# Columns of eight embedding tables from one-hot products on TensorE instead of gathers

## The chip, the cores and the metric

The kernel runs on one core of a Trainium2 chip. The metric is device microseconds (us) of one execution. Three runs of the kernel before took 315.02, 317.05 and 318.4 us, a median of 317.05. The engines are PE (TensorE: matrix products, with PEld for its weight loads), DVE (VectorE), ACT (ScalarE), POOL (GpSimd, which issues the gathers) and SP (SyncE, which issues plain transfers).

## The reference

For each of 512 samples, one row of 256 numbers is taken from each of 32 tables by `ids`. The products of all pairs of these 32 rows (496 of them), with 16 dense inputs behind them, pass through three dense layers.

```
e = jnp.stack([tbl_0[ids[:, 0]], tbl_1[ids[:, 1]], ..., tbl_31[ids[:, 31]]], axis=1)   # 512 x 32 x 256
dots = jnp.einsum('bnd,bmd->bnm', e, e)
z = dots[:, iu, ju]                                  # upper triangle, 496 numbers
h = jnp.concatenate([z, dense_ctx], axis=1)          # 512 inputs
h = jnp.maximum(h @ W_top1 + b_top1, 0.0)            # 512
h = jnp.maximum(h @ W_top2 + b_top2, 0.0)            # 256
y = h @ W_top3
```

All numbers are float32. Eighteen tables have 1000 rows, ten have 1250 and four have 12500.

## The kernel before

Every engine runs a program of its own, written out in order, and the engines wait for each other on semaphores. The samples go in 32 units (`u`) of 16 samples; 16 samples by 32 tables are 512 rows, four parts (`g`) of 128.

- **POOL** gathers one part by one indirect transfer (128 rows of 1 KB, L201) into a ring of 8 units (`RING`). From unit 8 on it first waits until PE has transposed the unit that lay in that place of the ring. Two parts of unit 30 are not gathered: SP loads their 256 rows one by one (L181, L182), behind its loads of the weights.
- **PE** in iteration `u` transposes part 0 of unit `u` (two products with the identity, L372), does `gram(u - 1)`, the pair products of the unit before (32 calls per unit, L389), then transposes parts 1 to 3 of unit `u`, and signals `transposed`. Before iterations 9, 17, 25 and 29 end, it also runs the three dense layers of the samples that are complete (layer 1 L408, layers 2 and 3 L447, L455). The last two batches use other forms (L420, L434).
- **DVE and ACT** each copy half of the transposed unit out of PSUM into `embT` (L164, 512 columns each); `gram(u)` waits for both. After every fourth unit they spread the pair products into the layout of layer 1 (L158), and they clip the layers' outputs.

The order of PE's work is thus fixed by the program. What comes early or late is decided by three waits: PE for the copies (L164), the copies for the transposes, POOL for `transposed`.

## Time and profile before

| | |
|---|---|
| runs | 315.02, 317.05, 318.4 us |
| profiled execution, own time | 317.69 us |
| its span, first to last instruction | 315.9 us |
| PE, PEld busy | 186.6 us (59%), 151.3 us (48%) |
| POOL busy | 119.8 us (38%) |
| DVE, ACT busy | 51.3 us (16%), 47.5 us (15%) |
| granted TensorE clock, mean | 0.689 of full speed |

The profiled execution's own time is 1.8 us more than its span. Shares are means over the span, and the kernel has three stretches: up to about 55 us POOL gathers the first units and PE does little; up to about 245 us each unit takes several us; after that POOL has nothing left to do, and the dense layers make the end. "issue" as the cause of an idle time means that the engine waited for nothing that the profile shows.

### The profile page before, as it was taken

To read this page: it belongs to the slowest core of one execution; us is meant where nothing else is said; L and a number is where in the kernel's file an instruction comes from. 1 tells how busy PE (TensorE), PEld (TensorE's weight loads), DVE (VectorE), ACT (ScalarE), POOL (GpSimd) and SP (SyncE) were. 2 spreads that over 40 slices of the span, in tenths; PEclk is the share of its full clock that TensorE was granted. 3 is DMA by queue.
4 is the path that set the end of the run, shared out by engine and by line. 5 is a ranking of instruction groups with operands and counts; after the bars stand their busy time and mean duration, and the time that the engine had idled before them with its cause. 6 is when DMAs were issued, how large, how long until landed. Compare 5 with 4: busy or idle time off the path is not lost.

```text
span 315.9 us, 6922 instructions
## 1 busy us (share of the span) xinstructions
PE 186.6 (59%) x2760; PEld 151.3 (48%) x2760; DVE 51.3 (16%) x143; ACT 47.5 (15%) x143; POOL 119.8 (38%) x131
## 2 busy tenths in 40 slices
PE   1410002555555549755555549856576698699897
PEld 0200001444444439534444439634444597699675
DVE  3000000001300130200300030201310303401531
ACT  0200000001200120100300030101210302301531
POOL 5777771444444440444444440444465000000000
PEclk9999999855555557965555556965556589755777
DMA  2873331222222220222222220132222100000000
GB/s 47 287 266 104 110 103 34 72 68 70 71 68 70 69 70 2 63 78 68 72 69 70 70 69 4 51 82 71 66 68 72 32 0 2 4 0 0 2 2 2
DMA packets 8515, 19.99 MB, mean 63 GB/s; under 512 B 2882, under 2 KB 3266, under 8 KB 8484
## 3 DMA queue, kind: packets, MB, share of 16 engines
q0 software_dynamic: 6048, 16.52, 18.1%
q1 hardware_dynamic: 2004, 3.03, 2.9%
q8 instruction: 22, 0.36, 0.5%
q14 instruction: 9, 0.07, 0.1%
q10 hardware_dynamic: 432, 0.00, 0.1%
HBM read 19.54 MB, written 0.00 MB: 62 GB/s over the span
## 4 chain that ended last, share of the span: by engine, by line
PE 52%; issue 35%; DVE 11%; ACT 1%; ACTq 0%
PE gram_ps L389 21%; PE mlp_ps L408 14%; PE embT_ps L372 10%; DVE embT L164 6%; DVE dots L158 5%; PE mlp_ps L447 4%; PE embT_ps L420 1%; PE embT_ps L447 1%; PE mlp_ps L420 1%; PE mlp_ps L455 1%; DVE h2T L333 1%; ACTq L209 0%; ACT L164 0%; PE mlp_ps L434 0%; PE embT_ps L434 0%
## 5 line engine op out<-in xcount | busy, mean ns | idle before, releaser
L201 POOL DMA_INDIRECT emb<-in_tables,rows x126 | 119.3, 947 | 124.4 <-PE embT_ps L372 91.4
L389 PE MATMUL gram_ps<-embT 128*32 128x32 f32 x2048 | 64.3, 233 | 113.5 <-issue 93.0
L389 PEld LDWEIGHTS gram_ps<-embT 128*32 128x32 f32 x2048 | 46.8, 140 | 137.9 <-issue 106.9
L372 PE MATMUL embT_ps<-ident,emb 128*128 128x128 f32 x252 | 57.0, 386 | 13.3 <-DMA emb<-in_tables,rows 8.9
L372 PEld LDWEIGHTS embT_ps<-ident,emb 128*128 128x128 f32 x252 | 42.6, 199 | 18.8 <-issue 11.1
L164 DVE COPY embT<-embT_ps 128x512 f32<-128x512 f32 x32 | 22.1, 691 | 150.6 <-PE embT_ps L372 143.7
L164 ACT ACTIVATE embT<-embT_ps 128x512 f32<-128x512 f32 x32 | 19.1, 598 | 160.3 <-PE embT_ps L372 160.1
L408 PE MATMUL mlp_ps<-dots,w 128*128 128x128 f32 (+1 forms) x256 | 43.0, 351 | 0.0
L408 PEld LDWEIGHTS mlp_ps<-dots,w 128*128 128x128 f32 x256 | 42.3, 264 | 0.3
L158 DVE COPY dots<-gram_ps 32x112 f32<-32x112 f32 (+5 forms) x80 | 20.9, 261 | 39.7 <-PE gram_ps L389 38.7
L158 ACT ACTIVATE dots<-gram_ps 32x112 f32<-32x112 f32 (+5 forms) x80 | 19.4, 243 | 39.8 <-PE gram_ps L389 39.0
L447 PE MATMUL mlp_ps<-h1T,w 128*128 128x128 f32 (+2 forms) x80 | 12.7, 324 | 0.0
L447 PEld LDWEIGHTS mlp_ps<-h1T,w 128*128 128x128 f32 x80 | 12.3, 243 | 0.0
L326 DVE TENSOR_SCALAR h1T<-mlp_ps,b 128x128 f32<-128x128 f32 (+2 forms) x10 | 2.7, 313 | 55.8 <-PE mlp_ps L408 54.9
L234 ACT ACTIVATE h1T<-mlp_ps,b 128x128 f32<-128x128 f32 (+2 forms) x10 | 2.9, 338 | 39.3 <-PE mlp_ps L408 38.5
L455 PE MATMUL mlp_ps<-h2T,w 128*1 128x128 f32 (+2 forms) x20 | 3.4, 269 | 0.5
L420 PE MATMUL embT_ps<-w,dots 128*32 128x256 f32 x32 | 3.6, 634 | 0.0
L164 ACT ACT_TABLE_LOAD x1 | 1.3, 1283 | 11.7 <-issue 11.7
L333 DVE TENSOR_SCALAR h2T<-mlp_ps,b 128x128 f32<-128x128 f32 (+2 forms) x5 | 1.6, 317 | 7.5 <-PE mlp_ps L447 7.5
L252 ACT ACTIVATE y_sb<-mlp_ps 1x64 f32<-1x64 f32 (+1 forms) x8 | 1.4, 204 | 7.7 <-PE mlp_ps L455 7.7
L455 PEld LDWEIGHTS mlp_ps<-h2T,w 128*1 128x1 f32 x20 | 1.0, 88 | 2.7 <-DVE h2T L333 1.6
L420 PEld LDWEIGHTS embT_ps<-w,dots 128*32 128x32 f32 x32 | 1.4, 169 | 1.4 <-issue 1.4
(32 smaller groups left out, 22.1 us busy)
## 6 DMA issues: line engine op xcount, KB each, us to landing
emb_single<-in_tables SPq DMA_DIRECT2D x256, 1.0 KB
w<-in_w SPq DMA_DIRECT2D x8, 256.0 KB
emb<-in_tables,rows POOLq DMA_INDIRECT x126
w<-in_w SPq DMA_DIRECT2D x1, 512.0 KB
ids_sb<-in_ids SPq DMA_DIRECT2D x1, 68.0 KB, 2.1
dots<-in_dense_t SPq DMA_DIRECT2D x1, 64.0 KB
w<-in_w ACTq DMA_DIRECT2D x1, 1.0 KB, 1.9
b<-in_b ACTq DMA_DIRECT2D x1, 2.0 KB, 1.8
```

Source lines behind the costliest of these rows:

```text
L158: return copy(dst, src.rearrange("i g j -> i j g"), *args)
L164: return copy(dst, src, *args)
L201: pool.indirect_dma_start(emb[:, u % RING, g, :], None, tables, bass.IndirectOffsetOnAxis(rows[:, g, u:u + 1], 0),).then_inc(emb_here[u % ...
L234: last = act.activation(h1T[:, m, 0:UNIT * BATCHES[b][1]], h1_ps(b, m), ACT.Relu, bias=b1[:, m:m + 1])
L326: last = dve.tensor_scalar(h1T[:, m, 0:UNIT * BATCHES[b][1]], h1_ps(b, m), b1[:, m:m + 1], 0.0, ALU.add, ALU.max)
L333: dve.tensor_scalar(h2T[:, 1, 0:n], h2_ps(b, 1), b2[:, 1:2], 0.0, ALU.add, ALU.max).then_inc(h2_dve, 1)
L372: last = pe.transpose(embT_ps[u % 2][c][:, g, :], src[:, P * c:P * (c + 1)], ident[:, :])
L389: last = pe.matmul(gram_ps[k % 2][FIELDS * t:FIELDS * (t + 1), slot, :], e, e, start=(c == 0), stop=(c == CHUNKS - 1))
L408: last = pe.matmul(h1_ps(b, m), w1[:, j, P * m:P * (m + 1)], dots[:, j, columns(b)], start=(j == 0), stop=(j == JO - 1))
L420: last = pe.matmul(part_ps(b, h)[FIELDS * t:FIELDS * (t + 1), :], dots[:, j + t, columns(b)], w1[:, j + t, half * h:half * (h + 1)], start ...
L447: last = pe.matmul(h2_ps(b, m), w2[:, c, P * m:P * (m + 1)], h1T[:, c, 0:n], start=(c == 0), stop=(c == M1 - 1))
L455: last = pe.matmul(y_ps(b, 0, n), w3[:, c:c + 1], h2T[:, c, 0:n], start=(c == 0), stop=(c == M2 - 1))
```

## The change

Eight of the 1000-row tables (`PICKED`) are placed last in the order of the tables, so that they are exactly part 3 of every unit. For samples 256 to 511 (units 16 to 31) this part is no longer gathered nor transposed. Its columns are made by products instead:

- SP loads each picked table whole (1000 rows, 125 partitions by 8 rows, 1 MB), three ahead of the weights, five between the row loads.
- ACT rounds a table to a shorter float format (`high`, float32r), DVE subtracts to get the rest (`low`, float32r).
- DVE makes eight one-hot matrices per table (125 rows by 256 samples, one for each of the 8 rows that lie in a partition).
- PE multiplies: per table and half of the 256 columns 8 x 2 products (`high`, `low`) into one PSUM bank. `pick(f, 0)` stands behind `gram(u - 1)`, `pick(f, 1)` behind the transposes of iteration `u`, for u = 2 to 8 and 10.
- DVE and ACT copy the result to `pickedT`, and DVE copies 16 samples of it into `embT` in each of units 16 to 31.

With these go three smaller edits: the ring has 6 units instead of 8, SP loads one part of unit 30 by rows instead of two (128 rows instead of 256), and the weights of layer 1 are rearranged on the host for the new order of the tables.

```diff
-RING = 8
+RING = 6
+PICKED = (20, 22, 23, 25, 26, 28, 30, 31)
+ROWS_EACH = 8
+PICKED_UNIT = 16
+PICK_AT = {u: f for f, u in enumerate((2, 3, 4, 5, 6, 7, 8, 10))}
+PICKS_UNTIL = (7, 8, 8, 8, 8, 8)
+RAW = 3
+SPLIT = 2
-SINGLE = [(UNITS - 2, 0), (UNITS - 2, 1)]
+SINGLE = [(UNITS - 2, 0)]
+def gathered_parts(u):
+    return PARTS if u < PICKED_UNIT else PARTS - 1
...
+            def load_table(f):
+                if f >= RAW:
+                    sp.wait_ge(high_done, f - RAW + 1)
+                    sp.wait_ge(low_done, f - RAW + 1)
+                sp.dma_start(raw[0:TABLE_P, f % RAW, :, :], picked_tables[f]).then_inc(raw_here[f % RAW], 16)
+
             sp.dma_start(ids_sb[:, :], ids).then_inc(ids_here, 16)
+            sp.dma_start(slot_row[:, :], slot_rows).then_inc(slot_row_here, 16)
+            sp.dma_start(picked_sb[:, :, :], picked_ids.partition_broadcast(P)).then_inc(picked_here, 16)
...
+            for f in range(RAW):
+                load_table(f)
...
             for i in range(0, SINGLE_ROWS, AT_ONCE):
+                if i // AT_ONCE + RAW < len(PICKED):
+                    load_table(i // AT_ONCE + RAW)
...
-                for g in range(PARTS):
+                for g in range(gathered_parts(u)):
...
+            split_table(0)
             for u in range(UNITS):
                 take_embT(u)
+                if u in PICK_AT:
+                    if PICK_AT[u] + 1 < len(PICKED):
+                        split_table(PICK_AT[u] + 1)
+                    take_pick(PICK_AT[u])
...
+                last = evict(dve.tensor_copy, u, 0)
+                if u >= PICKED_UNIT:
+                    at = UNIT * (u - PICKED_UNIT)
+                    last = dve.tensor_copy(embT[:, u % HELD, :, :, FIELDS - len(PICKED):],
+                                           pickedT[:, :, at:at + UNIT, :])
+                last.then_inc(embT_dve, 1)
+            def split_table(f):
+                if f >= SPLIT:
+                    dve.wait_ge(pick_done, CHUNKS * (f - SPLIT + 1))
+                dve.wait_ge(high_done, f + 1)
+                at = slice(0, TABLE_P)
+                dve.tensor_tensor(low[at, f % SPLIT, :, :], raw[at, f % RAW, :, :],
+                                  high[at, f % SPLIT, :, :].bitcast(fp32), ALU.subtract).then_inc(low_done, 1)
+            def one_hots(f):
+                if f >= 1:
+                    dve.wait_ge(pick_done, CHUNKS * f)
+                for s in range(ROWS_EACH):
+                    dve.tensor_scalar(onehot[0:TABLE_P, s, :], picked_sb[0:TABLE_P, f, :],
+                                      float(PICKED_ROWS - 1), slot_row[0:TABLE_P, s:s + 1],
+                                      ALU.min, ALU.is_equal).then_inc(onehot_done, 1)
...
+            def pick(f, c):
+                if c == 0:
+                    pe.wait_ge(low_done, f + 1)
+                if f >= 1:
+                    pe.wait_ge((pick_dve, pick_act)[c], f)
+                if f == PICKS_UNTIL[0] and c == 0:
+                    pe.wait_ge(y_ready, 1)
+                for s in range(ROWS_EACH):
+                    if c == 0:
+                        pe.wait_ge(onehot_done, ROWS_EACH * f + s + 1)
+                    for n, part in enumerate((high, low)):
+                        last = pe.matmul(pick_ps(c), part[0:TABLE_P, f % SPLIT, s, P * c:P * (c + 1)],
+                                         onehot[0:TABLE_P, s, :],
+                                         start=(s == 0 and n == 0), stop=(s == ROWS_EACH - 1 and n == 1))
+                last.then_inc(pick_done, 1)
...
                 transposes(u, (0,))
                 gram(u - 1)
+                if u in PICK_AT:
+                    pick(PICK_AT[u], 0)
...
-                transposes(u, (1, 2, 3))
+                transposes(u, range(1, gathered_parts(u)))
+                if u in PICK_AT:
+                    pick(PICK_AT[u], 1)
```

PE, iteration 4, before (line, operation, written tile and read tiles, shape, waits; `emb_here4_1` is the arrival of part 1 of unit 4):

```order
L372 MATMUL embT_ps00<-ident,emb 128x128 [waits emb_here4_0,embT_act,embT_dve]
L372 MATMUL embT_ps01<-ident,emb 128x128
L389 MATMUL gram_ps0<-embT 32x32 [waits embT_act,embT_dve]
L389 MATMUL gram_ps0<-embT 32x32 x31
L372 MATMUL embT_ps00<-ident,emb 128x128 [waits emb_here4_1]
...
L372 MATMUL embT_ps00<-ident,emb 128x128 [waits emb_here4_3]
```

The same iteration of the change (L499 is `gram`, L516 `pick`, L482 the transposes; the rows left out repeat the pair above them):

```order
L499 MATMUL gram_ps0<-embT 32x32 x31
L516 MATMUL mlp_ps0<-onehot,high 128x256 [waits onehot_done,pick_dve,low_done]
L516 MATMUL mlp_ps0<-onehot,low 128x256
L516 MATMUL mlp_ps0<-onehot,high 128x256 [waits onehot_done]
...
L482 MATMUL embT_ps00<-ident,emb 128x128 [waits emb_here4_1]
...
L482 MATMUL embT_ps00<-ident,emb 128x128 [waits emb_here4_3]
...
L516 MATMUL mlp_ps1<-onehot,high 128x256 [waits pick_act]
```

Sixteen products now stand between the pair products and the transposes that end the iteration, and sixteen more between these and the next iteration.

DVE, from the copy of unit 3 on, before:

```order
L164 COPY embT<-embT_ps 128x4x16x8 [waits gram_done,transposed]
L158 COPY dots<-gram_ps 32x7x16 [waits gram_done]
L158 COPY dots<-gram_ps 32x8x16 x3
...
L164 COPY embT<-embT_ps 128x4x16x8 [waits gram_done,transposed] x4
L158 COPY dots<-gram_ps 32x7x16 [waits gram_done]
```

and in the change, from the copy of unit 4 on (L209 takes the product out of PSUM, L396 is `split_table`, L404 `one_hots`):

```order
L203 COPY embT<-embT_ps 128x4x16x8 [waits gram_done,transposed]
L209 COPY pickedT<-mlp_ps 128x256 [waits pick_done]
L396 TENSOR_TENSOR low<-raw,high 125x2048 [waits high_done,pick_done]
L404 TENSOR_SCALAR onehot<-picked_sb,slot_row 125x256 [waits pick_done]
L404 TENSOR_SCALAR onehot<-picked_sb,slot_row 125x256 x7
```

Where DVE went from copy to copy, ten instructions now lie between two of them in seven iterations.

POOL, the gathers from the start on, before:

```order
L191 ISA [waits ident_zeroed]
L191 AFFINE_SELECT ident<-ident 128x128
L201 DMA emb<-in_tables,rows 128x256 [waits rows_ready] x4
L201 DMA emb<-in_tables,rows 128x256 x28
L201 DMA emb<-in_tables,rows 128x256 [waits transposed]
L201 DMA emb<-in_tables,rows 128x256 x3
```

and in the change (below the dots, from unit 16 on):

```order
L258 DMA emb<-in_tables,rows 128x256 [waits rows_ready] x4
L258 DMA emb<-in_tables,rows 128x256 x20
L258 DMA emb<-in_tables,rows 128x256 [waits transposed]
L258 DMA emb<-in_tables,rows 128x256 x3
...
L258 DMA emb<-in_tables,rows 128x256 [waits transposed]
L258 DMA emb<-in_tables,rows 128x256 x2
```

POOL waits for the first time behind 24 gathers instead of 32, and has 111 to issue instead of 126.

## Rows read from the trace of the kernel before

**Rows 1.** Page: busy tenths of 40 slices (POOL, clock); chain by engine.

```profile
POOL 5777771444444440444444440444465000000000
PEclk9999999855555557965555556965556589755777
...
PE 52%; issue 35%; DVE 11%; ACT 1%; ACTq 0%
```

**Rows 2.** Waits: who waited for whom, us in total, times, longest.

```profile
PE gram_ps L389 <- issue: 93.0, 109, 2.6
POOL emb L201 <- PE embT_ps L372: 91.4, 23, 12.1
```

**Rows 3.** Timeline 0 to 56: start, us, engine, line, what, [idle before].

```profile
3.44 1.10 POOL L201 DMA_INDIRECT emb<-in_tables,rows  x1 [1.91 <-DVE rows L286]
3.69 0.41 DVE L290 TENSOR_TENSOR single_low<-single_sb 1x256 int32<-1x256 int32 x1
...
13.63 42.43 SPq L182 DMA_DIRECT2D emb_single<-in_tables  x17
...
47.38 0.95 POOL L201 DMA_INDIRECT emb<-in_tables,rows  x1 [0.30 <-issue]
...
54.11 0.37 PE L389 MATMUL gram_ps<-embT 128*32 128x32 f32 x7 [0.50 <-issue]
...
55.99 0.69 DVE L164 COPY embT<-embT_ps 128x512 f32<-128x512 f32 x1 [43.54 <-PE embT_ps L372]
```

**Rows 4.** Timeline 140 to 165: one unit, from unit 11's copy.

```profile
143.61 0.69 DVE L164 COPY embT<-embT_ps 128x512 f32<-128x512 f32 x1 [7.22 <-PE embT_ps L372]
143.84 0.95 POOL L201 DMA_INDIRECT emb<-in_tables,rows  x1 [3.22 <-PE embT_ps L372]
144.35 1.19 PE L389 MATMUL gram_ps<-embT 128*32 128x32 f32 x44 [0.36 <-DVE embT L164]
...
147.60 0.95 POOL L201 DMA_INDIRECT emb<-in_tables,rows  x1 [0.30 <-issue]
...
149.60 0.43 PE L389 MATMUL gram_ps<-embT 128*32 128x32 f32 x11 [1.16 <-issue]
...
149.96 1.97 PE L372 MATMUL embT_ps<-ident,emb 128*128 128x128 f32 x8
```

**Rows 5.** Timeline 114 to 262: copies of units 10, 15, 18, 21, 22, 23, 25; last row load.

```profile
135.69 0.69 DVE L164 COPY embT<-embT_ps 128x512 f32<-128x512 f32 x1 [5.25 <-PE embT_ps L372]
...
175.27 0.69 DVE L164 COPY embT<-embT_ps 128x512 f32<-128x512 f32 x1 [7.19 <-PE embT_ps L372]
...
198.04 0.64 SPq L182 DMA_DIRECT2D emb_single<-in_tables  x2
...
207.09 0.69 DVE L164 COPY embT<-embT_ps 128x512 f32<-128x512 f32 x1 [5.02 <-PE embT_ps L372]
...
229.21 0.69 DVE L164 COPY embT<-embT_ps 128x512 f32<-128x512 f32 x1 [5.53 <-PE embT_ps L372]
...
235.42 0.69 DVE L164 COPY embT<-embT_ps 128x512 f32<-128x512 f32 x1 [5.52 <-PE embT_ps L372]
...
240.32 0.69 DVE L164 COPY embT<-embT_ps 128x512 f32<-128x512 f32 x1 [4.21 <-PE embT_ps L372]
...
261.22 0.69 DVE L164 COPY embT<-embT_ps 128x512 f32<-128x512 f32 x1
```

**Rows 6.** Lines by form: shapes, count | busy us, mean ns | idle before.

```profile
L164 ACT ACTIVATE embT<-embT_ps 128x512 f32<-128x512 f32 x32 | 19.1, 598 | 160.3 <-PE embT_ps L372 160.1
...
L326 DVE TENSOR_SCALAR h1T<-mlp_ps,b 128x128 f32<-128x128 f32 x6 | 1.8, 346 | 39.9 <-PE mlp_ps L408 39.9
...
L229 ACT ACTIVATE part_sb<-mlp_ps 128x256 f32<-128x256 f32 x1 | 0.4, 384 | 0.0
```

**Rows 7.** Two stretches, L420 alone: PE busy (records), PEld busy, granted clock, DMA, GB/s.

```profile
298.12:299.90 1.78, 1.78 (x32) 0.94 (x25) 1.00 0.00 0
306.53:310.10 3.57, 3.57 (x32) 1.32 (x32) 0.50 0.02 5
```

More of the change, by code:

```diff
@@ L19 @@
 SLOTS = UNIT // STRIPS
-RING = 8
+RING = 6
 HELD = 3
 TABLE_ROWS = 80500
+PICKED = (20, 22, 23, 25, 26, 28, 30, 31)
+PICKED_ROWS = 1000
+ROWS_EACH = 8
+TABLE_P = PICKED_ROWS // ROWS_EACH
+ORDER = [f for f in range(FIELDS) if f not in PICKED] + list(PICKED)
+PICKED_UNIT = 16
+PICKED_FROM = UNIT * PICKED_UNIT
+PICKED_N = SAMPLES - PICKED_FROM
+PICK_AT = {u: f for f, u in enumerate((2, 3, 4, 5, 6, 7, 8, 10))}
+PICKS_UNTIL = (7, 8, 8, 8, 8, 8)
+RAW = 3
+SPLIT = 2
 SPREADS = [(4 * n, 4) for n in range(7)] + [(28, 2), (30, 1), (31, 1)]
@@ L67, in build_program @@
         emb_single = sbuf("emb_single", [P, len(SINGLE), DIM])
+        picked_sb = sbuf("picked_sb", [P, len(PICKED), PICKED_N], int32)
+        slot_row = sbuf("slot_row", [P, ROWS_EACH])
+        raw = sbuf("raw", [P, RAW, ROWS_EACH, DIM])
+        high = sbuf("high", [P, SPLIT, ROWS_EACH, DIM], fp32r)
+        low = sbuf("low", [P, SPLIT, ROWS_EACH, DIM], fp32r)
+        onehot = sbuf("onehot", [P, ROWS_EACH, PICKED_N], fp32r)
+        pickedT = sbuf("pickedT", [P, CHUNKS, PICKED_N, len(PICKED)])
         embT = sbuf("embT", [P, HELD, CHUNKS, UNIT, FIELDS])
@@ L98, in build_program @@
         rows_ready = sem("rows_ready")
+        picked_here = sem("picked_here")
+        slot_row_here = sem("slot_row_here")
+        raw_here = [sem(f"raw_here{r}") for r in range(RAW)]
+        high_done = sem("high_done")
+        low_done = sem("low_done")
+        onehot_done = sem("onehot_done")
+        pick_done = sem("pick_done")
+        pick_dve = sem("pick_dve")
+        pick_act = sem("pick_act")
         single_clamped = sem("single_clamped")
@@ L217, in take_embT, with take_pick @@
                 evict(act.activation, u, 1, ACT.Copy).then_inc(embT_act, 1)
+            def split_table(f):
+                act.wait_ge(raw_here[f % RAW], 16 * (f // RAW + 1))
+                if f >= SPLIT:
+                    act.wait_ge(pick_done, CHUNKS * (f - SPLIT + 1))
+                act.activation(high[0:TABLE_P, f % SPLIT, :, :], raw[0:TABLE_P, f % RAW, :, :],
+                               ACT.Copy).then_inc(high_done, 1)
+            def take_pick(f):
+                act.wait_ge(pick_done, CHUNKS * f + 2)
+                evict_pick(act.activation, f, 1, ACT.Copy).then_inc(pick_act, 1)
             def place_dots(k):
@@ L334, in clip_h2 @@
                                   ALU.add, ALU.max).then_inc(h2_dve, 1)
+            dve.wait_ge(slot_row_here, 16)
+            dve.wait_ge(picked_here, 16)
+            one_hots(0)
+            split_table(0)
             for u in range(UNITS):
                 take_embT(u)
+                if u in PICK_AT:
+                    take_pick(PICK_AT[u])
+                    if PICK_AT[u] + 1 < len(PICKED):
+                        split_table(PICK_AT[u] + 1)
+                        one_hots(PICK_AT[u] + 1)
                 if u in (9, 17, 25):
@@ L373, in transposes @@
                                             ident[:, :])
-                if parts[-1] == PARTS - 1:
+                if parts[-1] == gathered_parts(u) - 1:
                     last.then_inc(transposed, 1)
@@ L486, in _ @@
             gather_strips(4)
-            transposes(u, (2, 3))
+            transposes(u, (2,))
             gram(u)
@@ L503 @@
     tables = [a[f"tbl_{f}"] for f in range(FIELDS)]
-    ids_in = a["ids"]
-    heights = np.array([t.shape[0] for t in tables])
+    ids_in = a["ids"][:, ORDER]
+    heights = np.array([tables[f].shape[0] for f in ORDER])
+    assert all(tables[f].shape[0] == PICKED_ROWS for f in PICKED)
+    picked_ids = a["ids"][PICKED_FROM:, PICKED].T.reshape(-1)
     ids = ids_in.reshape(UNITS, UNIT, PARTS, JO).transpose(1, 3, 2, 0).reshape(P, PARTS, UNITS)
@@ L514 @@
     w1 = np.zeros((STRIPS, FIELDS, JO, HIDDEN1), a["W_top1"].dtype)
-    first, second = np.triu_indices(FIELDS, 1)
+    place = np.argsort(ORDER)
+    pair = place[np.stack(np.triu_indices(FIELDS, 1))]
+    first, second = pair.min(axis=0), pair.max(axis=0)
     w1[second // JO, first, second % JO] = a["W_top1"][:len(first)]
@@ L528 @@
     arrays = {
-        "tables": np.concatenate(tables, axis=0),
+        "tables": np.concatenate([tables[f] for f in ORDER], axis=0),
         "ids": np.concatenate([ids.reshape(P, -1), last_row, first_row], axis=1).astype(ids_in.dtype),
         "single_ids": single.astype(ids_in.dtype),
+        "picked_ids": picked_ids,
+        "slot_rows": np.arange(P * ROWS_EACH).reshape(P, ROWS_EACH).astype(np.float32),
         "dense_t": dense,
@@ L543 @@
     y = nc.dram_tensor("y", (SAMPLES, 1), mybir.dt.float32, kind="ExternalOutput").ap()
-    build_program(nc, t["tables"], t["ids"], t["single_ids"], t["dense_t"], t["w1"], t["b1"], t["w2"],
-                  t["b2"], t["w3"], y)
+    first_row = int(heights[:-len(PICKED)].sum())
+    picked_tables = [t["tables"][first_row + PICKED_ROWS * n:first_row + PICKED_ROWS * (n + 1), :].rearrange(
+        "(p s) d -> p s d", s=ROWS_EACH) for n in range(len(PICKED))]
+    build_program(nc, t["tables"], t["ids"], t["single_ids"], t["picked_ids"], t["slot_rows"], picked_tables,
+                  t["dense_t"], t["w1"], t["b1"], t["w2"], t["b2"], t["w3"], y)
     r = run_bass_kernel_spmd(nc, [{f"in_{name}": x for name, x in arrays.items()}], core_ids=[0])
```

21 lines of the change are left out of this document (17 added, 4 removed).

## The prediction

> **What bounds the kernel now.** I read the page first. By the chain of waits PE holds 52% of the end and "issue" 35%, in which PE waited for nothing that the profile shows; the slices show that this falls where POOL is busy, up to about 245 us, and that TensorE runs there mostly at the lower of its two clock levels [rows 1]. The list of waits names both sides: 93.0 us of PE standing before pair products for "issue", and 91.4 us of POOL waiting for PE's transposes, 23 times [rows 2]. So the two take turns. One unit of the timeline shows how [rows 4]. Unit 11's copy starts at 143.61 and POOL's first gather at 143.84. PE begins the pair products at 144.35, runs 44 at once, then gets a few instructions through now and then until 149.60, two microseconds after the start of the fourth gather (147.60). Only then come the last 11 products and, at 149.96, the transposes that let POOL go again. The stand thus ends 149.60 - 143.61 = 6.0 us after the copy, and the next unit's copy follows 1.9 us later: 7.9 us per unit (143.61 - 135.69 = 7.92) [rows 4, 5].
>
> Two more rows belong to this. At the start POOL issues 36 gathers without a wait (units 0 to 8), from 3.44 to 47.38, one per 43.94 / 35 = 1.255 us; the pair products of unit 0 only come free at 54.11, 6.7 us behind the last gather's start, and unit 1's copy is at 55.99 [rows 3]. And the stand is longer while SP loads single rows, which it also does only slowly beside the gathers (17 in 42.43 us [rows 3]): four units cost 175.27 - 143.61 = 31.7 us, 7.9 each, but four units after the last row load (198.04) cost 235.42 - 207.09 = 28.3, 7.1 each [rows 4, 5]. From about 261 us on, the 25th copy, the dense layers and unhindered units make the end.
>
> **What the change does, part by part.** I count from copy to copy, E(u) being the copy of unit u.
>
> Start. The ring of 6 lets 24 + 4 = 28 gathers go first. The last starts at 3.44 + 27 x 1.255 = 37.3; with the same 6.7 us PE is free at 44.1; with 1.9 us for transposes and 0.5 for pair products that ran ahead before, E(1) is 46.5 instead of 55.99: **-9.5 us**. ACT's rounding and DVE's first eight one-hot matrices and subtraction now stand ahead of unit 0's copy, but the stand covers them: they would have to end after about 40 us to count, and the 1 MB table that they need is issued at about 9 us. If that cover fails, the start gains nothing.
>
 A group of 16 costs 2.7 us (1.8 to 7.1). `pick(f, 1)` lies behind the transposes, where the stand begins; POOL's gathers cover it, and it pushes some pair products behind the stand (0.5 us). `pick(f, 0)` lies behind the stand, in the open. An iteration with products: 6.0 stand + 0.5 pair products + 2.7 + 1.1 transposes (they took 1.6 at the lower level [rows 4]) = **10.3 us** instead of 7.9.
>
> DVE and ACT in such an iteration: ACT's own copy 0.6, then the rounding of 2048 elements. ACT's rows give 598 - 384 = 214 ns for 256 elements more [rows 6], so 598 + 1536 x 0.836 = 1.9 us, ending at 2.5. DVE's slope is (691 - 346) / 384 = 0.9 ns, from its copy of 512 columns [rows 4] and its scalar operation on 128 [rows 6]: the subtraction takes 0.69 + 1536 x 0.0009 = 2.1 us, to 4.6; eight one-hot matrices of 256 elements 0.46 each, 3.7, to 8.3; the last two products and the transposes 1.5 more: 9.8. So this chain is just under PE's 10.3 and is the floor: faster products would only gain 0.5 us.
>
> Eight iterations have a `pick(f, 0)` in the open: 8 x (10.3 - 7.9) = **+19 us** (floor 8 x 1.9 = +15; with 7.1 us per group 8 x 6.8 = +54).
>
> Fewer gathers, E(10) to E(25) and a little beyond. That stretch is 261.22 - 135.69 = 125.5 us [rows 5]. In twelve iterations four gathers become three; unit 30's go from two to two and unit 31's from four to three, but the shorter ring moves these two units' gathers, five in all, behind two iterations that had none. Price of one gather: 1.255 us by POOL's spacing [rows 3], or (6.21 - 4.90) / 2 = 0.65 us, from 229.21 to 235.42 with four gathers and from there to 240.32 with two [rows 5]. I take 1.0: 12 for the twelve iterations, nothing for the two between, less 2.6 for the five late ones (partly beside a dense layer): -9.4. SP is quiet earlier, with 128 rows instead of 256: six iterations at 0.8 us, -5. From unit 16 on two transposes less (0.2 us each at the lower level) but a further small copy on DVE ahead of `gram`: -1.5 in all. Together **-16 us** (-8 with gathers at 0.65 and SP as now; -22 with 1.255).
>
> Sum: -9.5 + 19 - 16 = -6.5 on the profiled execution's 317.69, 311.2. That execution lies 0.6 us above the median of 317.05, so I say 311.
>
> Weights: the table loads stand ahead of them on SP's queue, but layer 1 first needs them in iteration 9, past 100 us; nothing. Row loads end before unit 30 by far; nothing.
>
> One row against a rule: a subtraction-like DVE instruction with two SBUF inputs ran from 3.69 to 4.10, inside a gather of POOL from 3.44 to 4.54, and neither held the other up by its length [rows 3]. The Trainium skill, page "SBUF — State Buffer", section "Who interferes with whom", says that such an instruction contends with a GpSimd instruction that reads SBUF, and that DVE in a 2-port mode makes the other block fully. By the row the sum stays 311; by the rule it is the second rival.
>
> **The rivals.** *The products cost a whole float32 pass.* For it: no row shows the new format, and their stationary side is 128 columns of four bytes as before. With the mean of both clock levels, 0.335 us, a group is 5.4 us, an iteration 13.0, eight of them +41 instead of +19: 333 us, slower. It decides from 0.22 us per product, where the gain of 6.5 is used up. Against it: the split into two parts would then buy nothing over one float32 product.
>
> *DVE holds up POOL.* The subtraction begins about 2.5 us after the copy and falls on the third and fourth gathers. If these wait for its 2.1 us, the stand ends at 8 instead of 6 and the iteration takes 12.2: 7 x 1.9 = 13 us more, 324, slower. For it: seven such subtractions and sixty-four one-hot operations stand beside gathers where DVE was idle before. Against it: the row above.
>
> *The stand shrinks.* SP issues little in iterations 2 to 5, and the products keep PE at the higher clock level. Iterations at 8.8, under the floor if one-hot matrices run faster than their slope, give 8 x 0.9 = +7: about 300 us.
>
> *The gathers bound less than I count.* If PE's own chain of copy, pair products and transposes is what most of the later units cost (as in 235.42 to 240.32), the late stretch gives -10, and the sum is 317: no change.
>
> **The numbers.** Forecast 0.42 (304 to 318), whole pass 0.13, DVE against POOL 0.17, shorter stand 0.13, gathers bound less 0.15. I predict 311 us. The range of 301 to 328 takes in half of the shorter stand and nearly all of the DVE case and leaves out most of the whole-pass case. About 1% is what a measurement here can tell from no change (314 to 320): faster 0.34 + 0.13 + 0.03 = 0.50, same 0.08 + 0.12 = 0.20, slower 0.30.
>
> **What would show it.** E(1) near 46 us; copies 10 us apart from unit 2 to 8 and near 6 from unit 11 on; a product of 0.11 at the higher and 0.22 us at the lower level; gathers still 1.25 us apart beside the subtraction; SP's last row load before 170 us. I am wrong if E(1) is past 50, if pick iterations take over 11 us, or if later units stay above 7 us.

## The result: 7% faster, three times the forecast gain

The changed kernel takes 295.96 us (median of ten runs, 293.46 to 298.47), the kernel before 315.28 us beside it (ten runs, 313.34 to 318.4). The ratio is 0.9337, interval 0.9293 to 0.9382. The forecast was 311 us, range 301 to 328: the sign was right, the time lies outside the range.

One thing must be known for every number below. The kernel before had medians of 314 to 315 us in the series of the result and in the next three, and of 300 and 301 us in the last two; the changed kernel took 296 and 293 in the two series that it ran in. The same chip gave the kernel before 314 us in two of these series and 300 in the last, so the chip does not decide it. So ratios are compared within a series, and causes by the copies of the units in the traces. The copy of unit 28 is often given for this: what lies behind it, the last dense layers, took between 30.9 and 43.9 us in the traces (last section), so a total can mislead by as much as 13 us. Where a kernel's runs in a series split into two lengths, only their median and span are given.

The profile after, page: busy tenths of 40 slices (POOL, granted clock) and the chain of waits by engine.

```profile
POOL 4777735266645676153335550345535111000000
PEclk9999999997977989997657557995555599655699
...
PE 55%; issue 27%; DVE 12%; ACT 5%; ACTq 0%; DVEq 0%
```

Its waits (who for whom, us in total, times, longest):

```profile
POOL emb L258 <- PE embT_ps L482: 92.9, 25, 11.7
...
PE gram_ps L499 <- issue: 55.3, 78, 12.6
```

Against [rows 1] and [rows 2]: "issue" falls from 35% to 27% of the chain, and PE's standing before pair products from 93.0 us to 55.3, though POOL waits for PE as long as before (92.9 against 91.4). Where the time went is read from four copies, those of units 1, 10, 25 and 31, in the timeline of the changed kernel (start, us, engine, line, what):

```profile
44.63 0.69 DVE L203 COPY embT<-embT_ps 128x512 f32<-128x512 f32 x1 [15.03 <-PE embT_ps L482]
...
134.64 0.69 DVE L203 COPY embT<-embT_ps 128x512 f32<-128x512 f32 x1 [8.62 <-PE embT_ps L482]
...
238.71 0.55 DVE L203 COPY embT<-embT_ps 128x384 f32<-128x384 f32 x1
...
280.66 0.55 DVE L203 COPY embT<-embT_ps 128x384 f32<-128x384 f32 x1
```

Before, they lie at 56.00 [rows 3], 135.69, 261.22 [rows 5] and 301.77, and the spans are 315.9 and 291.6.

| stretch | before | after | difference | forecast | difference by a second trace of the changed kernel |
|---|---|---|---|---|---|
| to E(1) | 56.0 | 44.6 | -11.4 | -9.5 | -11.6 |
| E(1) to E(10), with the products | 79.7 | 90.0 | +10.3 | +19 | +14.3 |
| E(10) to E(25), fewer gathers | 125.5 | 104.1 | -21.5 | -16 (and a little beyond) | -24.6 |
| E(25) to E(31) | 40.6 | 42.0 | +1.4 | 0 | +0.7 |
| E(31) to the end | 14.1 | 10.9 | -3.2 | 0 | -3.2 |
| sum | | | -24.3 | -6.5 | -24.5 |

The second trace (experiment 6) gives the same sum, shared out otherwise: the largest miss is in the iterations with the products in the one, and in the late stretch in the other. Common to both are the seven iterations from E(1) to E(8), 66.9 and 67.1 us where 72 were forecast. Unit 5 of the changed kernel shows why:

```profile
83.69 0.69 DVE L203 COPY embT<-embT_ps 128x512 f32<-128x512 f32 x1 [2.49 <-PE embT_ps L482]
83.92 0.95 POOL L258 DMA_INDIRECT emb<-in_tables,rows  x1 [3.10 <-PE embT_ps L482]
...
85.72 0.55 PE L499 MATMUL gram_ps<-embT 128*32 128x32 f32 x39
...
86.19 2.29 DVE L396 TENSOR_TENSOR low<-raw,high 125x2048 fp32r<-125x2048 f32 x1 [1.24 <-ACT high L281]
86.42 2.88 POOL L258 DMA_INDIRECT emb<-in_tables,rows  x1 [0.30 <-issue]
86.71 0.27 PE L499 MATMUL gram_ps<-embT 128*32 128x32 f32 x3 [0.44 <-issue]
...
87.48 0.42 PE L499 MATMUL gram_ps<-embT 128*32 128x32 f32 x22 [0.50 <-issue]
88.40 2.52 DVE L404 TENSOR_SCALAR onehot<-picked_sb,slot_row 125x256 fp32r<-125x256 int32 x8
...
89.60 0.95 POOL L258 DMA_INDIRECT emb<-in_tables,rows  x1 [0.30 <-issue]
...
91.79 1.48 PE L482 MATMUL embT_ps<-ident,emb 128*128 128x128 f32 x6
```

The subtraction begins 2.5 us after the copy, as forecast, and the third gather beside it takes 2.88 us instead of 0.95: DVE does hold POOL up. A gather that takes longer than its 0.95 us in this way is called held below. Yet PE's stand does not grow to 8 us. It ends at 87.48, 3.8 us after the copy, while that gather is still held; before, it ended after 6.0 [rows 4]. The fourth gather, at 89.60, comes when the pair products are through. The seven copies from unit 1 to 8 are then 66.9 / 7 = 9.6 us apart, not 10.3.

### The profile page after: what moved, and what is told of

It reads as the page before. It is cut to its first block, busy times and chain, and to the rows that moved or that the text cites. A ratio compares the mean times of both kernels' runs of the same rounds, so it can differ in the third digit from the quotient of the medians.

```text
span 291.6 us, 7110 instructions
## 1 busy us (share of the span) xinstructions
PE 194.0 (67%) x2984; PEld 167.4 (57%) x2984; DVE 95.0 (33%) x239; ACT 64.4 (22%) x159; POOL 120.6 (41%) x116
## 4 chain that ended last, share of the span: by engine, by line
PE 55%; issue 27%; DVE 12%; ACT 5%; ACTq 0%; DVEq 0%
PE gram_ps L499 15%; PE mlp_ps L538 14%; PE mlp_ps L516 10%; PE embT_ps L482 8%; ACT high L281 5%; DVE dots L196 4%; PE mlp_ps L577 4%; DVE embT L203 3%; DVE low L396 2%; DVE embT L386 1%; PE embT_ps L577 1%; DVE onehot L404 1%; PE mlp_ps L550 1%; PE embT_ps L550 1%; DVE h2T L434 1%
## 5 line engine op out<-in xcount | busy, mean ns | idle before, releaser
L258 POOL DMA_INDIRECT emb<-in_tables,rows x111 | 120.1, 1082 | 120.7 <-PE embT_ps L482 92.9
L499 PE MATMUL gram_ps<-embT 128*32 128x32 f32 x2048 | 50.4, 221 | 74.1 <-issue 55.3
L499 PEld LDWEIGHTS gram_ps<-embT 128*32 128x32 f32 x2048 | 37.3, 130 | 92.2 <-issue 67.0
L482 PE MATMUL embT_ps<-ident,emb 128*128 128x128 f32 x222 | 45.9, 353 | 15.1 <-DMA emb<-in_tables,rows 13.8
L203 DVE COPY embT<-embT_ps 128x512 f32<-128x512 f32 (+1 forms) x32 | 19.9, 623 | 88.5 <-PE embT_ps L482 88.2
L203 ACT ACTIVATE embT<-embT_ps 128x512 f32<-128x512 f32 (+1 forms) x32 | 17.4, 543 | 130.1 <-PE embT_ps L482 130.0
L482 PEld LDWEIGHTS embT_ps<-ident,emb 128*128 128x128 f32 x222 | 34.2, 182 | 18.5 <-issue 10.2
L516 PE MATMUL mlp_ps<-onehot,high 125*128 125x256 f32 x128 | 40.7, 343 | 5.6 <-DVE onehot L404 5.6
L516 PE MATMUL mlp_ps<-onehot,low 125*128 125x256 f32 x128 | 38.4, 323 | 0.0
L516 PEld LDWEIGHTS mlp_ps<-onehot,high 125*128 125x128 f32 x128 | 29.7, 232 | 6.9 <-DVE low L396 6.1
L516 PEld LDWEIGHTS mlp_ps<-onehot,low 125*128 125x128 f32 x128 | 30.0, 235 | 0.0
L396 DVE TENSOR_TENSOR low<-raw,high 125x2048 fp32r<-125x2048 f32 x8 | 18.3, 2292 | 24.2 <-ACT high L281 24.2
L404 DVE TENSOR_SCALAR onehot<-picked_sb,slot_row 125x256 fp32r<-125x256 int32 x64 | 20.2, 386 | 0.0
L281 ACT ACTIVATE high<-raw 125x2048 fp32r<-125x2048 f32 x8 | 15.2, 1905 | 0.0
```

The source lines that it names most:

```text
L203: return copy(dst, src, *args)
L258: pool.indirect_dma_start(emb[:, u % RING, g, :], None, tables, bass.IndirectOffsetOnAxis(rows[:, g, u:u + 1], 0),).then_inc(emb_here[u % ...
L281: act.activation(high[0:TABLE_P, f % SPLIT, :, :], raw[0:TABLE_P, f % RAW, :, :], ACT.Copy).then_inc(high_done, 1)
L396: dve.tensor_tensor(low[at, f % SPLIT, :, :], raw[at, f % RAW, :, :], high[at, f % SPLIT, :, :].bitcast(fp32), ALU.subtract).then_inc(low_ ...
L404: dve.tensor_scalar(onehot[0:TABLE_P, s, :], picked_sb[0:TABLE_P, f, :], float(PICKED_ROWS - 1), slot_row[0:TABLE_P, s:s + 1], ALU.min, AL ...
L482: last = pe.transpose(embT_ps[u % 2][c][:, g, :], src[:, P * c:P * (c + 1)], ident[:, :])
```

## The experiments

**1. Does a held gather free PE?** To the kernel before, a DVE instruction that nothing needs is added behind the copies of units 10 to 17.

```diff
+                if 10 <= u < 18:
+                    dve.wait_ge(extra_done, u - 9)
+                    dve.tensor_tensor(extra[0:125, 2, :], extra[0:125, 0, :], extra[0:125, 1, :], ALU.subtract).then_inc(extra_done, 1)
```

Expected: 

> The kernel before with one extra DVE subtraction of 2048 columns, two SBUF inputs, right behind the copies of units 10 to 17; its result is not used. Theory (DVE holds a gather up, and while POOL is held PE gets its instructions through): the gather beside it takes 2.5 to 2.9 us instead of 0.95, the stand of PE ends 4 to 5 us after the copy instead of 6.0, and these units take 6.5 to 7.5 us instead of 7.9, so 305 to 314 in all. Rival (the second rival of the prediction: the stand ends behind the last gather, so a held gather lengthens it by as much): units of 9.5 to 10, 329 to 334. Third: the held gather changes nothing in the units' length, 315 to 318.

Measured: 292.27 us beside 314.4, ratio 0.9302 (0.9236 to 0.9367). The total shows too much: of 25.1 us between the two traces, 12.2 lie ahead of unit 28's copy (259.86 instead of 272.02) and 12.9 behind it, where no gather is left to be held. Useless work on an idle engine thus gains some 12 us, and without the end's 13 the total would be about 305, the low edge of the theory. Timeline, units 14 and 15:

```profile
154.51 0.69 DVE L166 COPY embT<-embT_ps 128x512 f32<-128x512 f32 x1 [0.89 <-PE embT_ps L378]
154.75 0.95 POOL L203 DMA_INDIRECT emb<-in_tables,rows  x1 [0.30 <-issue]
155.12 2.28 DVE L315 TENSOR_TENSOR extra<-extra 125x2048 f32<-125x2048 f32 x1
...
155.26 1.05 PE L395 MATMUL gram_ps<-embT 128*32 128x32 f32 x45 [0.36 <-DVE embT L166]
156.00 2.22 POOL L203 DMA_INDIRECT emb<-in_tables,rows  x1 [0.30 <-issue]
156.73 0.54 PE L395 MATMUL gram_ps<-embT 128*32 128x32 f32 x19 [0.42 <-issue]
...
157.20 1.97 PE L378 MATMUL embT_ps<-ident,emb 128*128 128x128 f32 x8
...
158.78 0.69 DVE L166 COPY embT<-embT_ps 128x512 f32<-128x512 f32 x1 [1.38 <-PE embT_ps L378]
```

With one gather held to 2.22 us, PE runs 45 and 19 pair products with hardly a pause and the transposes behind them; the unit takes 4.3 us instead of 7.9. POOL falls behind meanwhile and catches up beside the dense layer of iteration 17 (21.9 us from copy to copy instead of 15.8). From E(10) to E(18) the net is 57.2 against 71.4, -14.2.

The same with one SBUF input, `dve.tensor_scalar(..., 1.0, 0.0, ALU.mult, ALU.add)`:

Expected: 

> As the kernel with the extra subtraction, but with a DVE instruction of one SBUF input and the same 2048 columns (multiply by 1, add 0) in its place. If it is the second SBUF input that holds POOL, gathers stay at 0.95 us, units at 7.9 us, and the total at 315 to 318. If any DVE instruction in SBUF does it, the numbers are those of the subtraction.

Measured: 301.65 us, 0.9589 (0.9477 to 0.9701). My expectation that it holds nothing fell; it holds for a shorter time, since the instruction is shorter. The ratio is mostly the end's: from E(10) to E(18) only 3.5 us are won, up to unit 28's copy 4.1, and 13.0 of the 17.1 us between the traces lie behind it.

```profile
160.71 1.22 DVE L315 TENSOR_SCALAR extra<-extra 125x2048 f32<-125x2048 f32 x1
160.79 1.95 POOL L203 DMA_INDIRECT emb<-in_tables,rows  x1 [0.30 <-issue]
```

The traces also show what decides whether a gather is held: which of the two begins first. In unit 14 above, the gather of 154.75 is under way when the subtraction begins at 155.12, and it takes its usual 0.95 us; the next one, at 156.00, begins beside the subtraction and ends at 158.22, 0.82 us after it. So it is in all traces: 31 gathers had begun 0.02 to 0.88 us ahead of such a subtraction and took 0.94 to 0.98 us (one 1.04), and 112 that began beside one ended 0.81 to 0.83 us after it; the one gather that began within 0.01 us of a subtraction was not held. The one-input instruction here held gathers that had begun 0.06 to 0.37 us ahead of it as well; these six ended 0.12 us after it. One that had begun 0.72 us ahead was not held.

**2. The changed kernel with less hold.** The subtraction is replaced by an instruction with one input that writes zeros, so the remainders are left out.

```diff
-                dve.tensor_tensor(low[...], raw[...], high[...].bitcast(fp32), ALU.subtract)
+                dve.tensor_scalar(low[...], raw[...].bitcast(int32), 0.0, 0.0, ALU.mult, ALU.add)
```

Expected: 

> The changed kernel with the DVE subtraction replaced by a DVE instruction of the same 2048 columns that has one input, read as integers, and writes zeros; the small remainders are thus left out of the products. Like the one-hot operations (integers in, beside a gather of 0.95 us) it should hold no gather. Theory (held gathers let PE through, and that is why the pick iterations take 9.6 instead of the predicted 10.3 us): all gathers 0.95 us, the stand ends 5.5 to 6 us after the copy instead of 3.8 to 4.3, seven iterations of 10.3 to 11 and layer 1's iteration 1.5 longer: 300 to 305. Rival (DVE's chain sets these iterations whatever POOL does): 292 to 297. Rival (a held gather costs its delay, as the prediction's second rival had it): 284 to 289.

Measured: 305.39 us beside 314.34, 0.9712 (0.9646 to 0.9779), within the theory's 300 to 305 but for 0.4 us. The hold is not gone, but less than half (unit 5, whose copy is at 87.31):

```profile
89.81 1.23 DVE L396 TENSOR_SCALAR low<-raw 125x2048 fp32r<-125x2048 int32 x1 [1.25 <-ACT high L281]
90.04 1.82 POOL L258 DMA_INDIRECT emb<-in_tables,rows  x1 [0.30 <-issue]
...
91.92 0.33 PE L499 MATMUL gram_ps<-embT 128*32 128x32 f32 x8 [0.45 <-issue]
```

The stand ends 4.6 us after the copy, and E(1) to E(10) takes 103.3 us instead of 90.0, though DVE has less to do. That is 23.6 more than before: somewhat above the +19 that I forecast without any hold. With nothing held the stand is as it was: in a second trace of the changed kernel (experiment 6) the rounding in unit 8's iteration came late, and the subtraction missed the gathers. There the copy is at 111.45, the last gather is not held, and the stand ends 5.9 us after the copy; from this copy to the next 16.3 us pass, against 12.4 in the first trace, where a gather was held:

```profile
115.45 0.95 POOL L258 DMA_INDIRECT emb<-in_tables,rows  x1 [0.30 <-issue]
...
117.36 0.53 PE L499 MATMUL gram_ps<-embT 128*32 128x32 f32 x23 [0.53 <-issue]
...
117.86 2.29 DVE L396 TENSOR_TENSOR low<-raw,high 125x2048 fp32r<-125x2048 f32 x1 [5.17 <-ACT high L281]
```

**3. What the products cost.** One product per group; the other fifteen are left out.

Expected: 

> The changed kernel with one product per group instead of sixteen (the other fifteen are left out); loads, rounding, subtraction, one-hot matrices, copies and the smaller number of gathers stay. Theory (DVE's chain is the floor of the pick iterations, so the products themselves are nearly free): iterations of 8.6 to 9.5, total 288 to 293. Rival (products are paid in the open, 16 x 0.17 x 8 as predicted): iterations of 7, 274 to 280. Rival (the products keep TensorE at its higher clock level and so shorten layer 1 and the transposes): clock at 0.5 from 60 to 130 us, layer 1 in iteration 9 at 9 to 10 us instead of 7.4, total 293 to 299.

Measured: 294.87 us, 0.9328 (0.9244 to 0.9412), as with all sixteen, and 2 us above the theory's range. From E(1) to E(7), where nothing else differs, six iterations took 54.2 us against 57.2: 0.5 us each. Behind that, the tables came later (rounding 5.7 us after unit 7's copy, where it is 0.5 after unit 5's in the changed kernel) and iteration 8 took 14.6 us instead of 9.7. Iteration 9 lost 3.7 more: its subtraction met no gather, and layer 1 ran at a granted clock of 0.79 instead of 1.00 and took 9.2 us instead of 7.4, as the second rival of this run had it. So the total does not price the products; the six iterations do. In them DVE's chain is the floor, as the prediction had it: PE waits for the one-hot matrices.

```profile
75.58 2.52 DVE L404 TENSOR_SCALAR onehot<-picked_sb,slot_row 125x256 fp32r<-125x256 int32 x8
...
78.26 0.55 PE L514 MATMUL mlp_ps<-onehot,high 125*128 125x256 f32 x1 [3.19 <-DVE onehot L404]
```

In the changed kernel a product costs 0.21 us at the lower clock level and 0.12 at the higher, by the starts of these records:

```profile
108.72 0.41 PE L516 MATMUL mlp_ps<-onehot,high 125*128 125x256 f32 x1
...
108.93 0.41 PE L516 MATMUL mlp_ps<-onehot,low 125*128 125x256 f32 x1
...
111.27 0.28 PE L516 MATMUL mlp_ps<-onehot,low 125*128 125x256 f32 x1
...
111.39 0.28 PE L516 MATMUL mlp_ps<-onehot,high 125*128 125x256 f32 x1
```

**4. What a gather is worth.** The changed kernel, gathering all four parts to the end (`gathered_parts` returns `PARTS`), the products made for nothing.

Expected: 

> The changed kernel that still makes all products but gathers and transposes the fourth part for units 16 to 31 all the same, as before; the small DVE copy of the products is left out. It prices what the products replace. By the prediction (1.0 us per gather, 0.4 per two transposes): +9 to +13, 303 to 308. Rival (a gather less also shortens PE's stand, so the late stretch's surplus over the prediction is its): +15 to +20, 309 to 315. Rival (late units are bound by PE's chain): +2 to +6, 296 to 301.

Measured: 306.63 us, 0.9763 (0.9684 to 0.9842): +4.3 percentage points, some 13 us. From E(10) to E(25) it took 123.9 us against 104.1, for 15 gathers more: 1.32 us each, with the two transposes that go with it and less a small copy (1.5 against the second trace of the changed kernel, with 100.9 us). I took 1.0. The total shows too little here: behind unit 28's copy this run took 30.9 us, the changed kernel 40.3. That copy comes at 272.35 instead of 251.31, 21 us later, so it is the first rival (+15 to +20) and not the prediction's +9 to +13 that the copies bear out.

**5. The two small edits alone, on the kernel before.** `RING = 6`:

Expected: 

> The kernel before with a ring of 6 units instead of 8 and nothing else. Theory (the start is set by how many gathers go ahead without a wait): unit 1's copy comes at 44 to 47 us instead of 56.0, and the eight gathers taken from the start come back in iterations 30 and 31 at about 1 us each, partly beside a dense layer, so the total is 307 to 310. Rival (a gather is only moved, and costs later what it cost at the start): copy at 45, but the total within 1% of before, 314 to 318. Rival (the gathers that come back cost nothing): 304 to 306.

Measured: 304.94 us (300.1 to 307.2) beside 314.4. E(1) is 44.86, so the start's gain is the ring's alone. It was 12.5 us at E(20) and 8.1 at E(28): the gathers that came back cost 4, as the theory had it. The total fell into the range of the rival in which they cost nothing (304 to 306) because the trace's end is 4.6 us shorter than that of the kernel before (39.3 against 43.9). From E(1) to E(8) the granted clock was 1.00 here and 0.55 in the kernel before, and the stretch took 56.3 and 56.5 us: the clock does not set the units' length there.

`SINGLE = [(UNITS - 2, 0)]`:

Expected: 

> The kernel before with one part of unit 30 loaded by rows (128 rows) instead of two (256), the other gathered. Theory as in the prediction (units with row loads cost 7.9 us, without 7.1): the last row load near 145 instead of 198, six units at 0.8 us less, one gather more at 1: total 311 to 314. Rival (SP's row loads slow PE by much more than that and explain the surplus of the late stretch, about 6 us): 306 to 309. Rival (SP's row loads cost PE nothing, the units are shorter for another reason): 316 to 318, and units 15 to 19 stay at 7.9 us.

Measured: 307.99 us (300.5 to 310.0). The last row load comes at 122 instead of 198 us (I expected 145), and E(10) to E(25) takes 119.9 instead of 125.5: -5.6, where I took -5, and that with one gather more. The total lies in a rival's range (306 to 309); another 4.9 us come from the end. From E(10) to E(15), with no row load left, a unit takes 7.2 us instead of 7.9, so it is the theory that the copies bear out.

The ring set back to 8 in the changed kernel:

Expected: 

> The changed kernel with the ring of 8 units back. By what the ring of 6 did to the kernel before (copy of unit 1 earlier by 11 us, about 3 us given back at the end): copy of unit 1 at 55 to 57 instead of 44.6, total +7 to +9, 301 to 304. Rival (with fewer gathers the longer ring lets POOL end earlier, and that pays it back): 294 to 298.

Measured: 301.02 us, 0.9564 (0.9497 to 0.9632), E(1) at 55.86: the theory.

**6. Further holds, and POOL waiting by itself.** In the changed kernel, a useless subtraction behind the copies of units 12 to 27:

Expected: 

> The changed kernel with a further DVE subtraction of 2048 columns, two SBUF inputs, result not used, behind the copies of units 12 to 27. Theory (a held gather lets PE through in the late units too): those without a dense layer take 4 to 5 us instead of 5.4 to 7.1; part of it comes back where POOL is behind: 280 to 288. Rival (three gathers per unit leave too little stand to win from): 292 to 297. Rival (DVE's spreading of the pair products comes later and costs what is won): 296 to 302.

Measured: 283.33 us beside 314.01, 0.8981 (0.8893 to 0.9068), as the theory had it: from unit 18's copy to unit 19's 3.3 us pass instead of 5.4. Then POOL's own wait instead, two lines in POOL's loop:

```diff
+                    if u >= RING and g == 1:
+                        pool.wait_ge(gram_done, u - RING + 1)
```

Expected: 

> The changed kernel in which POOL, from unit 6 on, also waits for the pair products of the unit that had the place in the ring before its second gather: POOL holds itself up instead of being held by DVE. Theory (all that counts is that no gather is issued while PE takes its pair products): 280 to 290. Rival (the gathers then fall on the transposes and on the next unit's pair products, so the stand only moves): 293 to 300. Rival (POOL falls behind and PE waits for the rows): over 300.

Measured: 277.09 us beside 314.01, 0.8731 (0.8644 to 0.8817), better than the theory had it. And in the kernel before, with nothing else of the change:

Expected: 

> The kernel before with POOL's own wait for the pair products ahead of its second gather (from unit 8 on) and nothing else of the change. Theory (PE's stand beside the gathers is most of what a unit costs, and the place of the gathers decides it): late units 5 to 6 us instead of 7.1 to 7.9 (four gathers alone take 5.0), total 285 to 296, so that much of what the change gained could be had without products. Rival (four gathers per unit starve PE wherever they stand): units of 7 to 7.5, 303 to 312. Rival (POOL falls behind, PE waits for rows): 315 or more.

Measured: 280.18 us beside 301.07, 0.9317 (0.9261 to 0.9373). Its copies of units 11 to 15 (122.45 to 148.83) are 6.6 us apart, where they were 7.9 [rows 4, 5]. That lies between the theory and its rival. The total is below both, since the theory counted late units alone: in the trace unit 28's copy comes at 237.33 instead of 272.02, and of these 34.7 us 4.3 lie ahead of E(1) and 10.1 between E(1) and E(8). The two on one chip, with the changed kernel once more:

Expected: 

> The changed kernel once more, beside the kernel before with POOL's own wait, on one chip, because the kernel before took 314 us on the chips of three series and 301 on that of the fourth. Theory (the ratio holds on every chip): 0.925 to 0.945 of before. Rival (what differs between chips is what the change removes, so on a quick one it gains less): 0.95 to 0.98 if this chip's before is near 301.

Expected: 

> The kernel before with POOL's own wait, once more, now on the same chip as the changed kernel. Theory (the place of the gathers against PE's pair products is worth as much as the whole change): within 1.5% of the changed kernel beside it. Rival (on the other chip it was only quick because that chip was): 3% or more slower than the changed kernel.

Measured, beside 300.06: the changed kernel 292.68 (0.9734, 0.968 to 0.9788), the kernel before with POOL's wait 280.28 (272.2 to 281.9). Both theories missed. Two lines on POOL beat the whole change by 4%, and not by the end: up to unit 28's copy the traces take 238.53 and 251.16 us. With a kernel before at 300 the change itself gains 2.7%, as the rival had it, though not for the rival's reason, since the chip is one that gave 314 before.

**7. Without row loads.** In the kernel with POOL's wait, two iterations (11.7 and 13.8 us) waited for tables that stand between SP's row loads. Row loads dropped, in the changed kernel without and with POOL's wait:

Expected: 

> The changed kernel without loads of single rows: unit 30's first part is gathered, and SP loads tables and weights only. By the kernel before with one part by rows instead of two (its units beside row loads 8.0, without 7.1 us) a gain can only come where units are not bound by DVE: layer 1's iteration and the two units behind it, -2 to -4, less one gather of 1.3: 292 to 295. Rival (SP's issuing slows the whole stretch up to 143 us): 284 to 290. Rival (a further gather in the last units costs more than that): 296 to 299.

Expected: 

> The changed kernel with POOL's own wait and without loads of single rows. In the kernel with the wait alone, two iterations of the products (11.7 and 13.8 us instead of 9.7) waited for tables that SP loads between single rows. Theory (these waits go, the rest stays): 4 to 6 us less than with the wait alone (277): 270 to 274. Rival (one gather more and nothing won): 276 to 280.

Measured: 292.63 us beside 314.01 (0.9287, 0.9207 to 0.9367) without it; with it 269.7 beside 301.07 (0.8973, 0.8932 to 0.9013). This is the quickest version, with unit 28's copy at 226.58 (237.26 with the wait and the row loads): E(1) to E(10) falls from 96.0 us, with the wait alone, to 84.9. With the wait ahead of the first gather too, and with products from unit 12 on (also without POOL's wait):

Expected: 

> As the kernel with POOL's own wait and without loads of single rows, but the wait stands ahead of the first gather of a unit as well. Theory (each gather taken out of the pair products' way helps): 1 to 5 us less than that kernel. Rival (POOL stands idle for 2 us per unit that it needs, and PE waits for rows): 3 to 15 us more.

Expected: 

> As the kernel with POOL's own wait and without loads of single rows, with products for units 12 to 31 instead of 16 to 31 (320 columns). With the stand gone a gather is worth less than the 1.3 us per unit measured with it, so theory: no gain or 1 to 5 us more, by the longer one-hot matrices and products (0.4 us in eight iterations). Rival (POOL's gathers still bound the units): 3 to 6 us less.

Expected: 

> The changed kernel with the products for samples 192 to 511 (units 12 to 31) instead of 256 to 511: 320 columns instead of 256. Four gathers and eight transposes fewer at 1.3 us per unit, -5; one-hot matrices and products a quarter longer, 0.6 to 0.9 us in eight iterations, +5 to +7: 294 to 298. Rival (the longer products hide, DVE has room): 288 to 291. Rival (DVE is the floor and pays all of it, with the copies): 299 to 303.

Measured: 279.95 (0.9299, 0.924 to 0.9357), 271.74 (0.9054, 0.8988 to 0.9119) and, beside 314.01, 295.34 us (0.9414, 0.9338 to 0.949). The first gather is best left where it is, and more products win nothing, with the stand or without it.

## Why the prediction was right in sign and wrong in size

The profiled gain exceeds the forecast by 17.8 us, or 18.0 by the second trace. By the first trace 8.7 of these lie in the stretch with the products, 5.5 in the late one, 1.9 at the start and 1.8 behind E(25); by the second 4.7, 8.6, 2.1 and 2.5.

- **Start: right.** 46.5 forecast, 44.63 measured, and the ring alone does it (44.86). The cover for DVE's and ACT's early work held: unit 0's copy comes at 28.91 instead of 11.77 without effect.
- **Price of a product: right.** 0.17 between 0.11 and 0.45 forecast, 0.12 and 0.21 measured. The first rival, a whole float32 pass, is out.
- **DVE's chain: nearly right.** Rounding 1.9 us as forecast, subtraction 2.29 against 2.1, eight one-hot matrices 2.5 against 3.7; the products are worth 0.5 us per iteration beyond this floor, the very figure that the prediction gave. That is luck in part: the floor was 9.0 us where 9.8 was forecast, and the iteration 9.5 where it was 10.3.
- **The step that failed: "neither held the other up".** I weighed the second rival by one row, a subtraction of 0.41 us on one partition beside the first gather [rows 3], and dismissed it. That row could not show a hold. DVE's instruction began 0.25 us after the gather, and no subtraction that began after a gather, not even one of 2.29 us, made it longer than 1.04. (The 1.10 us of the gather in that row is no sign either: the first gather takes 1.09 or 1.10 in every kernel here, also in one without that instruction.) A gather that begins beside the subtraction is held: 2.88 us instead of 0.95. The Trainium skill, page "SBUF — State Buffer", section "Who interferes with whom", says that a DVE instruction with two SBUF inputs contends with a GpSimd instruction that reads SBUF, and that with DVE in a 2-port mode the one that issues first blocks the other. The trace agrees with the first, with 2.88 us beside the subtraction. For the second, a one-input instruction that did its 2048 columns in 1.22 us held a gather to 1.95; that it ran in such a mode is not shown by any row. It also held gathers that had begun up to 0.37 us ahead of it, so there the one that began first was the one held.
- **And the rival itself failed in its sign.** It took the end of the stand as tied to the last gather, so that a held gather had to add its delay. The stand is tied to how densely gathers are issued. While one is held, PE gets its instructions: the stand after the copy is 5.9 us with no hold, 4.6 with 0.9 us of it, 3.8 with 1.9. The forecast of +19 is near what the stretch costs with little hold (+23.6); with it the stretch cost +10.3. Of that difference 3.5 us lie in the iteration of layer 1, which depends on whether the subtraction meets a gather: the second trace has 16.3 us there. The third rival, a shorter stand, came nearest by its time (300 us) but not by its reason: a granted clock of 1.00 left the units as long as they were (experiment 5).
- **Late stretch: the right mechanism, a term too small.** The gather, taken at 1.0 us, measured 1.32 to 1.5. Between E(10) and E(25) ten gathers fewer are issued (44 instead of 54). The kernel before with one part by rows has SP's earlier end and one gather more, and won 5.6 there; eleven gathers at the measured 1.32 us give 14.5 more: 20.1 of the 21.5, or, at 1.5, some 22 of the second trace's 24.6. I had 15.9. The fourth rival, gathers that bound less, is out. The rest is not settled. The bound of -22 for a gather at 1.255 does not follow from the prediction's own terms, which give -18 to -19 with the five late gathers in them.
- **The end: not forecast.** The last 3.2 us went with the clock: from the copy of unit 31 on, the granted clock was 0.99 in the profiled run after and 0.68 before, with 144 PE records in both. Nothing in the change works there.

## What to carry to other kernels

A wait for "issue" beside another engine's gathers is a matter of order: ask at which point of the iteration the gathers are issued, and move them behind the instructions that the slow engine needs first, before paying for work that replaces them. Two lines on POOL did more than the eight picked tables. A rule of interference is not refuted by one row; look for a row of the size, and with the order of the two instructions, that the change will bring, or keep the rule's case in the range, with both signs.

## What was not expected of the hardware

PE's stand beside gathers is a rate: one to four records at a time, 0.7 to 1.5 us apart, while gathers follow each other, as in unit 11 of the kernel before; while one is held, one or two pauses of up to 0.5 us and then full speed (unit 5 and unit 14 above).

```profile
145.96 0.30 PE L389 MATMUL gram_ps<-embT 128*32 128x32 f32 x3 [0.41 <-issue]
...
146.71 0.33 PE L389 MATMUL gram_ps<-embT 128*32 128x32 f32 x4 [0.46 <-issue]
...
148.17 0.28 PE L389 MATMUL gram_ps<-embT 128*32 128x32 f32 x2 [1.13 <-issue]
```

What of a gather takes PE's instructions from it was not shown by any run. The kernel before with POOL's own wait shows the same rate in unit 14, whose copy is at 142.29. Three gathers, the last at 144.81, still slow its pair products; the next waits 1.83 us for them, and the stand ends 4.5 us after the copy instead of 6.0.

```profile
143.03 1.18 PE L391 MATMUL gram_ps<-embT 128*32 128x32 f32 x43 [0.36 <-ACT embT L164]
...
144.81 0.95 POOL L203 DMA_INDIRECT emb<-in_tables,rows  x1 [0.30 <-issue]
...
146.80 0.52 PE L391 MATMUL gram_ps<-embT 128*32 128x32 f32 x18 [1.11 <-issue]
...
147.59 0.94 POOL L203 DMA_INDIRECT emb<-in_tables,rows  x1 [1.83 <-PE gram_ps L391]
```

The last dense layers depend on the clock that is granted there, by up to 13 us. From the copy of unit 28 to that of unit 29 they took 16.97 us at 0.52 in the kernel before, 16.64 at 0.50 in the changed kernel and 9.50 at 1.00 in the kernel with the useless subtraction (stretch, its length, busy time and records of PE, PEld, DVE, ACT, POOL, granted clock, DMA, GB/s; in this order):

```profile
272.02:288.99 16.97, 16.23 (x136) 16.16 (x137) 1.17 (x4) 0.91 (x4) 0.00 (x0) 0.52 0.00 1
```

```profile
251.31:267.95 16.64, 15.82 (x134) 15.76 (x135) 1.24 (x5) 0.80 (x4) 0.00 (x0) 0.50 0.01 2
```

```profile
259.86:269.36 9.50, 8.75 (x137) 8.71 (x137) 1.17 (x4) 0.92 (x4) 0.00 (x0) 1.00 0.01 2
```

All three ran the same dense layers there, after a granted clock of 0.97 to 1.00 from unit 25's copy on. From unit 28's copy to the end it is 30.9 us in the last, 40.3 in the changed kernel and 43.9 in the kernel before. What sets the clock there is not shown. The 13 us between the first and the last are the size of the difference between the series with a kernel before at 314 and at 301. That this is its cause is argued: there is no trace of the kernel before at 301, and the mean granted clocks of its executions overlap (0.70 to 0.80 at 314 us, 0.72 to 0.83 at 301).
